# A decoder layer on one core: maxima placed by small DMAs, queries loaded in three runs, key loads moved behind the block's end, row scores first in each step

**Trace summary.** One profiled execution on the slowest core, in us unless ns is written; L12 is line 12 of the kernel. 1 busy time (PEld: TensorE's weight loads), 2 busy tenths in 40 slices (PEclk: granted clock), 3 DMA queues, 4 the chain that ended last, 5 costly groups with the idle time before them and its releaser, 6 DMA issues. The chain is left out here.

```text
span 1086.5 us, 18803 instructions
## 1 busy us (share of the span) xinstructions
PE 996.3 (92%) x5746; PEld 706.6 (65%) x5746; DVE 819.8 (75%) x1336; ACT 626.3 (58%) x1076; POOL 416.6 (38%) x332
## 2 busy tenths in 40 slices
PE   5589999999999999999999999999947988889997
PEld 4467877878778787788878778788732222235443
DVE  6898888979989997998998889787616667624424
ACT  4587667576575767667676675774302577740210
POOL 1046546546554564564565465366500001000001
PEclk9899999999999999999999999999967799999999
DMA  5645434534444443444344335351014611000001
GB/s 179 212 142 157 165 114 138 168 123 143 160 120 135 158 146 130 149 133 153 120 160 164 122 129 177 123 213 49 1 54 153 279 31 37 23 1 1 0 1 39
DMA packets 46463, 127.68 MB, mean 118 GB/s; under 512 B 7520, under 2 KB 13280, under 8 KB 45792
## 3 DMA queue, kind: packets, MB, share of 16 engines
q1 hardware_dynamic: 46432, 127.29, 35.5%
HBM read 123.47 MB, written 3.80 MB: 117 GB/s over the span
## 5 line engine op out<-in xcount | busy, mean ns | idle before, releaser
L884 PE MATMUL proj_ps<-h_hi,w_hi 128*128 128x512 f32 x568 | 229.4, 404 | 0.6 <-DVE w_lo L644 0.6
L654 DVE SCALAR_TENSOR_TENSOR conv_acc<-proj_ps,conv_w,conv_acc 128x510 f32<-128x510 f32 (+2 forms) x237 | 176.8, 746 | 61.2 <-ACT conv_acc L429 37.6
L884 PE MATMUL proj_ps<-h_hi,w_lo 128*128 128x512 f32 x568 | 222.0, 391 | 0.0
L884 PE MATMUL proj_ps<-h_lo,w_hi 128*128 128x512 f32 x568 | 221.6, 390 | 0.0
L354 POOL TENSOR_TENSOR y_tmp<-y_tmp,gate 128x512 f32<-128x512 f32 x64 | 130.1, 2033 | 224.8 <-DVE y_tmp L693 224.8
L429 ACT ACTIVATE conv_acc<-proj_ps,conv_b,conv_w 128x512 f32<-128x512 f32 x79 | 61.2, 775 | 161.8 <-PE proj_ps L884 161.4
L644 DVE TENSOR_TENSOR w_lo<-w_raw,w_hi 128x512 fp32r<-128x512 f32 x144 | 136.7, 971 | 12.9 <-ACT w_hi L421 12.9
L884 PEld LDWEIGHTS proj_ps<-h_hi,w_lo 128*128 128x128 f32 x568 | 106.6, 188 | 23.7
L884 PEld LDWEIGHTS proj_ps<-h_hi,w_hi 128*128 128x128 f32 x568 | 106.7, 188 | 22.7 <-issue 1.2
L884 PEld LDWEIGHTS proj_ps<-h_lo,w_hi 128*128 128x128 f32 x568 | 107.0, 188 | 20.2
L1332 DVE TENSOR_REDUCE nmax<-max_ps 128x1 f32<-128x512 f32 x128 | 82.5, 686 | 31.7 <-PE max_ps L1486 30.3
(11 more groups left out here) (249 smaller groups left out, 1612.8 us busy)
## 6 DMA issues: line engine op xcount, KB each, us to landing
w_raw<-in_w_main SPq DMA_DIRECT2D x72, 512.0 KB, 3.3
m_mat<-acs_rows SPq DMA_DIRECT2D x64, 512.0 KB, 5.1
wo_raw<-in_w_out SPq DMA_DIRECT2D x32, 512.0 KB, 3.3
off_mat<-exp_acs SPq DMA_DIRECT2D x64, 256.0 KB, 4.2
w<-in_w SPq DMA_DIRECT2D x2, 3072.0 KB, 16.9
q_st<-q_parts_d SPq DMA_DIRECT2D x48, 64.0 KB, 2.3
early_space<-in_ctxT SPq DMA_DIRECT2D x1, 2048.0 KB, 9.1
k_st<-k_parts_d SPq DMA_DIRECT2D x48, 32.0 KB, 1.8
```

The lines of the kernel that those rows point to most:

```text
L654: ins = nc.vector.scalar_tensor_tensor(acc[:, :, k:], src[:, :, :SEQ - k], conv_w[:, col, KC - 1 - k], acc[:, :, k:], ALU.mult, ALU.add)
L884: ins = nc.tensor.matmul(ps[:], w[:, n % WR, k, :], h[:, k, :], start=k == 0 and i == 0, stop=k == KD - 1 and i == 2)
```

**Timings so far.**

| what | value |
| --- | --- |
| median time | 1090.53 us |
| profiled execution: time, span | 1088.29 us, 1086.5 us |
| TensorE, VectorE, ScalarE busy, of the span | 92%, 75%, 58% |
| mean granted clock of TensorE | 0.97 |
| attention block's first TensorE instruction | 806.76 us |
| first scores of head 0; first values of head 0 | 843.8 us; 849.5 us |
| weight loads (wo 1 MB, small ones, w1 and w2 3 MB each) issued | 834.88 to 840.70 us |
| loads for head 3, 4, 5, 6, 7 start to be issued | 862.2, 878.0, 893.0, 908.1, 923.0 us |
| last head's end | 967 us |
| granted clock 824 to 843.8, 843.8 to 855.2, 861 to 966 us | 0.59, 0.51, 1.00 |

**Computes.**

```python
x = _layernorm(x + ssm_block(x))
# cross-attention: 512 tokens, 2 x 512 context rows, head width 16, 4 query heads to a key head
q = (query @ Wq).reshape(b, sq, 32, 16).transpose(0, 2, 1, 3)
k = (key @ Wk).reshape(b, sk, 8, 16).transpose(0, 2, 1, 3)
v = (value @ Wv).reshape(b, sk, 8, 16).transpose(0, 2, 1, 3)
k, v = jnp.repeat(k, 4, axis=1), jnp.repeat(v, 4, axis=1)
probs = softmax(einsum('bhqd,bhkd->bhqk', q, k) * 16 ** -0.5)
out = einsum('bhqk,bhkd->bhqd', probs, v)
x = _layernorm(x + out.transpose(0, 2, 1, 3).reshape(b, sq, 512) @ Wo)
x = _layernorm(x + moe_ffn(x))
```

**Patch.** Key loads of the first three heads move from the end of the first block to the second, the identities are loaded with the early inputs, and the mask goes. The queries' columns are reordered (through the order of Wq's columns) and stored by key head, so that a stack is loaded in three DMAs instead of six; they are stored in 24 DMAs instead of six. One unmasked ScalarE copy writes all 12 maxima rows to `m_rows`, and four DMAs per head place them in `q_st`, whose rows from 96 on GpSimd has set to zero. Row scores come first in a step, and the turning of the maxima one step earlier.

```diff
-TERMS = ((0, 0), (0, 1), (1, 0), (1, 1), (0, 2), (2, 0))
+TERMS = ((0, 0), (1, 0), (2, 0), (0, 1), (1, 1), (0, 2))
+Q_RUNS = ((0, 3), (3, 2), (5, 1))
...
             sp.dma_start(early.k_parts_d.rearrange("j p t -> p j t"), early.k_parts[:]).then_inc(early.k_out, 16)
-            sp.wait_ge(early.ones_set, RING)
-            sp.wait_ge(early.k_out, 16)
-            for kv in range(RING):
-                load_keys(sp, early, kv)
             sp.wait_ge(vec_step, V["ln"])
...
-            sp.dma_start(ident[:], A["ident"]).then_inc(const_in, 16)
-            sp.dma_start(ident_b[:], A["ident_b"]).then_inc(const_in, 16)
-            sp.dma_start(head_mask[:], A["head_mask"]).then_inc(const_in, 16)
+            sp.wait_ge(early.ones_set, RING)
+            sp.wait_ge(early.k_out, 16)
+            load_keys(sp, early, 0)
+
+            def store_queries(kv):
+                j, half = kv // 2, slice(kv % 2 * REP * AD, (kv % 2 + 1) * REP * AD)
+                for part in range(3):
+                    sp.dma_start(q_parts_d[kv, part].rearrange("d h t -> (d h) t"), q_parts[half, part, j]
+                                 ).then_inc(q_out[kv % 2], 16)
 
             def load_queries(kv):
...
+                for first, run in Q_RUNS:
+                    sp.dma_start(q_st[s][AD * first:AD * (first + run)],
+                                 q_parts_d[kv, 0:run].rearrange("j d h t -> (j d) h t")).then_inc(st_in[s], 16)
+
+            def load_maxima(kv):
+                s = kv % RING
+                sp.wait_ge(m_row_done, kv + 1)
+                for h in range(REP):
+                    rows = slice(ROWS + 3 * h, ROWS + 3 * h + 3)
+                    sp.dma_start(q_st[s][rows, h, :], m_rows[rows, :]).then_inc(max_in, 16)
+
+            sp.wait_ge(part3_done, 1)
+            store_queries(0)
+            store_queries(1)
+            sp.wait_ge(q_out[0], 3 * 16)
+            load_queries(0)
+            load_keys(sp, early, 1)
+            sp.wait_ge(q_out[1], 3 * 16)
+            load_queries(1)
+            load_keys(sp, early, 2)
+            sp.wait_ge(part3_done, 2)
+            store_queries(2)
+            store_queries(3)
+            sp.wait_ge(q_out[0], 2 * 3 * 16)
+            load_queries(2)
+            sp.wait_ge(part3_done, KD)
+            for kv in range(4, KVH):
+                store_queries(kv)
             sp.dma_start(wo[:], A["wo"]).then_inc(wo_in, 16)
...
             sp.dma_start(w1[:], A["w1"]).then_inc(w1_in, 16)
             sp.dma_start(w2[:], A["w2"]).then_inc(w2_in, 16)
+            sp.wait_ge(zero_set, RING)
+            load_maxima(0)
+            load_maxima(1)
+            for i in range(2):
+                sp.wait_ge(q_out[i], KVH // 2 * 3 * 16)
             for kv in range(RING, KVH):
                 sp.wait_ge(sc_ready, 8 * (kv - RING + 1))
                 load_keys(sp, early, kv)
                 load_queries(kv)
+                load_maxima(kv - 1)
+            load_maxima(KVH - 1)
...
-            def max_row(kv, s, h):
+            def max_rows(kv):
                 act.wait_ge(mT_ready, kv + 1)
                 rows = slice(ROWS, ROWS + MROWS)
-                nc.scalar.activation(q_st[s][rows, h, :], odd_ps[rows, :], ACT.Copy, scale=head_mask[rows, h:h + 1]
-                                     ).then_inc(m_row_done, 1)
+                nc.scalar.copy(m_rows[rows, :], odd_ps[rows, :]).then_inc(m_row_done, 1)
...
                 if n == 0:
-                    pe.wait_ge(m_row_done, REP * kv + REP)
+                    pe.wait_ge(max_in, REP * 16 * (kv + 1))
...
                 for n in range(8):
+                    if rest and n < 8 - AHEAD:
+                        row_scores(kv + 1, s1, n + AHEAD, None)
+                    if ahead and n >= 8 - AHEAD:
+                        row_scores(kv + 2, s2, n - 8 + AHEAD, visit + (s > 0))
                     values(kv, s, n)
...
-                    if rest and n < 8 - AHEAD:
-                        row_scores(kv + 1, s1, n + AHEAD, None)
-                    if ahead and n >= 8 - AHEAD:
-                        row_scores(kv + 2, s2, n - 8 + AHEAD, visit + (s > 0))
-                    if rest and n == 3:
+                    if rest and n == 2:
                         max_rows(kv + 1, s1)
```

More of the change, by code:

```diff
@@ L84, in __init__ @@
         self.ctxT, self.wk, self.wv, self.wq = place(CT), place(KVW), place(KVW), place(D)
+        self.ident = ctx.enter_context(nc.sbuf_tensor("ident", [P, P], F32))
+        self.ident_b = ctx.enter_context(nc.sbuf_tensor("ident_b", [P, P], BF16))
         self.k_parts = ctx.enter_context(nc.sbuf_tensor("k_parts", [P, 3, CT], BF16))
@@ L126, in ssm_block @@
         out_ps = [bank("out_ps%d" % t) for t in range(TT)]
-        ident = sb("ident", [P, P])
+        ident = early.ident
         causal = sb("causal", [P, P])
@@ L320, in _ @@
                     slot(Slot(s, g + 1, g))
-            for name, dst in (("wk", early.wk), ("ctxT", early.ctxT), ("wv", early.wv), ("wq", early.wq)):
+            for name, dst in (("wk", early.wk), ("ctxT", early.ctxT), ("wv", early.wv), ("wq", early.wq),
+                              ("ident_b", early.ident_b[:])):
                 sp.dma_start(dst, A[name]).then_inc(early.loaded, 16)
@@ L1041, in keys @@
             def keys(b):
-                pe.wait_ge(early.loaded, 4 * 16)
+                pe.wait_ge(early.loaded, 5 * 16)
                 if b == 0:
@@ L1075, in attention_ffn_block @@
 def attention_ffn_block(nc, A, x_acc, early):
-    q_parts_d = nc.dram_tensor("q_parts_d", [3, D, T], BF16).ap()
+    q_parts_d = nc.dram_tensor("q_parts_d", [KVH, 3, AD, REP, T], BF16).ap()
     with ExitStack() as ctx:
@@ L1093, in attention_ffn_block @@
                  sc_ps[1][:, 0, :], sc_ps[1][:, 1, :], pv_ps[:], odd_ps[:]]
-        ident = sb("ident2", [P, P])
+        ident, ident_b = early.ident, early.ident_b
         ctxT, wq = early.ctxT, early.wq
         v_tok, k_st, st_in = early.v_tok, early.k_st, early.st_in
-        head_mask = sb("head_mask", [P, REP])
         wo = sb("wo", [P, KD, D])
@@ L1110, in attention_ffn_block @@
         first = sb("first", [P, P])
-        ident_b = sb("ident_b2", [P, P], BF16)
         x1T = sb("x1T", [P, KD, T])
@@ L1115, in attention_ffn_block @@
         q_st = [sb(f"q_st{i}", [P, REP, T], BF16) for i in range(RING)]
+        m_rows = sb("m_rows", [P, T], BF16)
         nmax = sb("nmax", [P, RING, TT, REP])
@@ L1147, in attention_ffn_block @@
         sel_b = sb("sel_b", [P, NB, 2, NE])
-        const_in = sem("const_in")
         wo_in = sem("wo_in"); w1_in = sem("w1_in"); w2_in = sem("w2_in"); small_in = sem("small_in")
-        q_out = sem("q_out"); out_done = sem("out_done2")
+        q_out = [sem(f"q_out{i}") for i in range(2)]; max_in = sem("max_in"); zero_set = sem("zero_set"); out_done = sem("out_done2")
         xT_ready = sem("xT_ready"); xT_even = sem("xT_even"); xT_odd = sem("xT_odd")
@@ L1215, in _ @@
             pool.wait_ge(halves_set, 1)
+            for s in range(RING):
+                nc.gpsimd.memset(q_st[s][ROWS:P], 0.0).then_inc(zero_set, 1)
+            pool.wait_ge(zero_set, RING)
             pool.wait_ge(early.v_done, 3)
@@ L1276, in _ @@
             nc.scalar.copy(lead[:, 5:6], minus_half[:, 0:1]).then_inc(pv_done, 1)
-            act.wait_ge(const_in, 3 * 16)
-            for h in range(REP):
-                max_row(0, 0, h)
+            max_rows(0)
             def head(kv, s, more=True):
@@ L1283, in head @@
                     exps(kv, n)
-                    if n in (4, 5) and more:
-                        for h in (2 * n - 8, 2 * n - 7):
-                            max_row(kv + 1, (s + 1) % RING, h)
+                    if n == 4 and more:
+                        max_rows(kv + 1)
                 if more:
@@ L1467, in turn @@
                     ins.then_inc(ready, 1)
-            pe.wait_ge(const_in, 3 * 16)
             turn(x_acc, xT_ready, 4)
@@ L1482, in row_scores @@
                 if n == 0:
-                    pe.wait_ge(st_in[s], 16 * 2 * len(TERMS) * visit)
+                    pe.wait_ge(st_in[s], 16 * (len(TERMS) + len(Q_RUNS)) * visit)
                 for i in range(2):
@@ L1492, in max_rows @@
                 if not first:
-                    pe.wait_ge(m_row_done, REP * kv)
+                    pe.wait_ge(m_row_done, kv)
                     pe.wait_ge(attn_done, kv - 1 + 1)
@@ L1528, in turn_pv @@
                 pe.wait_ge(pv_done, kv + 1 + 1)
-                pe.wait_ge(m_row_done, REP * (min(kv + 2, KVH) if isinstance(kv, int) else kv + 2))
+                pe.wait_ge(m_row_done, min(kv + 2, KVH) if isinstance(kv, int) else kv + 2)
                 pe.wait_ge(attn_done, kv + 1)
@@ L1699 @@
     parts["wk"], parts["wv"] = rows_k(w["L0_xattn_Wk"]), rows_k(w["L0_xattn_Wv"])
-    parts["wq"], parts["wo"] = rows_k(w["L0_xattn_Wq"]), rows_k(w["L0_xattn_Wo"])
+    parts["wo"] = rows_k(w["L0_xattn_Wo"])
```

(5 more changed lines are left out.)

**Estimate beforehand.** TensorE was taken to bound the attention block. First scores about 4 us later, with the earlier start's 14 us spent, against about 12 us gained in heads and query waits gave -8 us: 1082.5 us, range 1071 to 1088 us.

**Effect.** The kernel needs nearly the same time, 0.41% more.

The changed kernel takes 1095.1 us (median of 20 runs, 1090.2 to 1099.8) against 1090.4 us before: ratio 1.0041, 95% interval 1.0028 to 1.0054. It is slower by 0.4%, or 4.7 us, where 8 us less was forecast. The profiled execution took 1093.1 us, its span 1091.2 us against 1086.5 us.

The account below looks back on a forecast made before the run.

Parts of the forecast that it names:

- The start of the block: End of the block before attention: without 18 key loads TensorE starts near 792.8 us, 14 us earlier, up to the first head's maxima.
- The queue: The one DMA queue: first head's maxima wait behind weight loads, land near 848 us; first scores start about 4 us later.
- The heads: Attention heads: one copy instead of four removes ScalarE waits, 1.7 us in six heads, with query waits about 12 us in all.
- case for slower: First head and later: maxima land later still, low clock lasts longer, every head waits 2 us for its maxima; 1096 us.
- The waits for the maxima in each head: Other heads: four small DMAs, 1.8 us of issuing and 1.8 us to land, just fit before the next scores.

**Why the prediction was wrong.**

The kernel became 4.7 us slower (1095.1 against 1090.4 us); 8 us faster, 1082.5 us, was forecast, with a range of 1071 to 1088 us. Of the 12.6 us between forecast and measured time, by the two traces, 7.5 us are the gain in the heads that did not come, 3.3 us the first scores and first values, which came later than forecast, and 1.9 us lie behind the attention block.

**What set the outcome.** Two costs ate two gains, and together were larger. The block starts 15.3 us earlier, but the DMAs that place the first key head's maxima are issued behind 8.0 MB of weight loads in the same queue, and TensorE stands still for 23.0 us. With the weight loads issued behind all maxima the standstill was 2.3 us and the kernel took 1075.7 us. With ScalarE's masked copies back and the weights left in place it took 1075.6 us. Second, the waits of 1.7 us per head for ScalarE are gone, and putting the row scores first in each step gives the same 1.7 us back in other places. With the row scores last and all else of the change kept, a head took 13.0 to 13.3 instead of 14.9 us and the kernel 1083.4 us. With the weight loads behind and the row scores last it took 1063.9 us.

**The start of the block: right.** It was forecast that without the key loads ahead of the block's end TensorE starts 14 us earlier, and is as much earlier up to the first head's maxima. It started 15.3 us earlier, 1.2 us of it because the block before ended earlier in that execution, and it was ready for the first scores at 826.8 us, 17.0 us earlier.

**The queue: right in kind, mis-sized.** It was forecast that small transfers wait for what is ahead of them, that the weight loads start near 825 us, and that the first scores come 4 us later than before. The loads started at 824.8 us and the scores came 6.0 us later. The mis-sized term is the 22.4 us from the first weight load's issue to the last one's landing. It was built on 16.9 us for a 3 MB load, and that is the median of two loads in one row: taken alone, the first took 13.3 us and the last 20.5 us, so that the last landed 25.9 us after the first weight load was issued. After the change this took 24.8 us, and the maxima came with it. Issuing the four DMAs of the maxima took 2.9 us here and not the 1.8 us forecast, but that cost nothing: they were all issued at 833.9 us, and the last load landed near 849.6 us. Another 1.3 us followed because one more pair of row scores now stands before the first values. The Trainium skill, DMA: Bandwidth & Descriptors, section Queues, rings and completion order, says that each DMA engine takes the descriptors of a ring in order. The trace agrees: with the same four 3 KB transfers the wait was 23.0 us behind the weights, to within 0.2 us of the last load's landing, and 2.3 us without them.

**The heads: the step that failed.** About 12 us were forecast for the heads: 1.7 us in six, 1 us in the seventh, and 0.9 us of waits for queries. Eight heads gave 4.5 us, and those of the loop next to nothing: 14.9 us against 15.0 us. The step took ScalarE's waits away and put nothing in their place; the waits for queries, which were to vanish, grew from 0.9 to 6.2 us. The kernel before had two limits of nearly the same height. The loads of the next stack are issued when a head's scores are complete. Before, the last of them landed 7.3 to 7.5 us after the first issue, and TensorE asked for it 7.5 us after it: two heads already waited. The change made the loads land 6.4 us after the first issue, about 1 us sooner, but TensorE now asked for them 5.4 us after it, 2.0 us sooner, most of it for two reasons: 1.1 us because the row scores no longer come behind the values and scores of a step, and 0.7 us because the one of ScalarE's two waits that lay in this stretch was gone. The forecast did not speak of the row scores coming first, although the diff shows it. Measured, the order costs 1.14 us of wait for the loads, 0.17 us of wait for the values' copy and 0.4 us of busy time per head. The order does much the same with the old copies: with four masked copies and row scores first a head took 15.0 us, of which TensorE waited 0.3 us for the exponentials, 0.5 us for the queries and 0.4 us for the values' copy. The forecast gain of 1.7 us was real where the row scores stayed last: 13.0 to 13.3 us a head against 15.0 us before, with no wait left in the loop. One copy in place of four and the earlier turning of the maxima have this together; no run parts them.

**A near hit that is chance.** The forecast's case for slower was 1096 us, close to the 1095.1 us measured, by three things. The maxima did land later, 849.8 instead of 848 us. But the low clock did not last longer behind the idle stretch (0.51 over the 11.4 us from the first scores on, before and after), and the heads did not wait 2 us each for their own maxima.

**The waits for the maxima in each head: right.** The four small DMAs were forecast to land just before a head's scores. Inside the loop no wait for them shows; only the step from the seventh to the eighth head, where no row scores fill the time, waits once, 1.0 us.

**The rest.** Behind the attention block the profiled execution took 1.9 us longer with the same instructions. The granted clock from 1001 to 1017 us was 0.79, and from 998 to 1013 us before, in the same work, 0.89. In the five altered kernels everything behind the attention block took 119.8 to 120.1 us, against 119.3 us before and 121.2 us after. One execution each does not settle whether the change has a part in it.

**What to carry to other kernels.**

When a DMA is put on a path that used an engine, look at what is already in its queue at that moment: four DMAs of 3 KB behind 8.0 MB of loads, the first of which is needed over 140 us later, cost 23 us. When a wait is taken away, look for the next one in the same stretch before counting it as gain, and count what a reordering asks for earlier. Reordering issues adds no work: here the order in the queue was worth 20 us, and the order within a step 12 us. And when a row of a profile stands for several transfers, its median is not the landing of the last: 16.9 us for two loads stood for 13.3 and 20.5 us.

**What the runs showed of the hardware.**

- A small DMA was not cheaper to issue: 0.64 us for 3 KB on three partitions, against 0.42 us for loads of 32 to 192 KB. Nor is it the size or the few partitions alone: the stores of the queries, 64 KB from 64 partitions each, took 0.60 us.
- With the keys loaded by three DMAs with a repeated source in place of six plain ones of the same bytes, the query loads behind them landed 4.8 instead of 2.8 us after the last issue. The Trainium skill, DMA: Bandwidth & Descriptors, section Rules for kernel authors, states that an outermost dimension below 16, such as a leading broadcast of c copies, keeps a DMA on at most c engines. That would fit the later landing; the trace does not show by itself which engines worked.
- Two 3 MB loads issued 0.5 us apart landed 13.3 and 20.5 us after their issues (12.4 and 19.2 us after the change).
- In the kernel with keys loaded by three DMAs, waits of 2.3, 2.0 and 2.3 us in a busy stretch were each followed by 3.7 us at a granted clock of 0.50 to 0.54. Behind waits of 1.1 us in the same place the clock stayed at 1.00, and so it did behind one of 2.2 us in the kernel with the weights behind alone. The length of the wait does not decide it alone.
